# Key and value projections of an attention block: fp32 matmuls replaced by three fp32r passes

**Profile.** One profiled execution on the slowest core, in us unless ns is written; L12 is line 12 of the kernel. 1 busy time (PEld: TensorE's weight loads), 2 busy tenths in 40 slices (PEclk: granted clock), 3 DMA queues, 4 the chain that ended last, 5 costly groups with the idle time before them and its releaser, 6 DMA issues. The chain is left out here.

```text
span 1523.8 us, 20591 instructions
## 1 busy us (share of the span) xinstructions
PE 1312.7 (86%) x6142; PEld 919.6 (60%) x6142; DVE 1134.9 (74%) x2447; ACT 1019.9 (67%) x2052; POOL 427.4 (28%) x423
## 2 busy tenths in 40 slices
PE   7825982889999999999999999999999998858981
PEld 5624772456666666665665666666666565646771
DVE  6914664778889789798798888978969877645663
ACT  4714761367787777867868778787786786555770
POOL 4641555530220212203203113022120300271553
PEclk8957997779999999999999999999999999789996
DMA  8535652110101101101011010110110101125543
GB/s 301 197 116 190 227 174 65 28 31 17 39 14 41 36 14 41 31 17 46 9 39 43 9 39 18 37 40 11 42 35 12 41 12 67 40 71 189 194 158 92
DMA packets 81518, 107.45 MB, mean 71 GB/s; under 512 B 24217, under 2 KB 65875, under 8 KB 73970
## 3 DMA queue, kind: packets, MB, share of 16 engines
q1 hardware_dynamic: 75520, 97.69, 21.8%
q0 software_dynamic: 5888, 8.46, 1.7%
HBM read 62.63 MB, written 27.74 MB: 59 GB/s over the span
## 5 line engine op out<-in xcount | busy, mean ns | idle before, releaser
L1181 DVE TENSOR_TENSOR w_hi<-hbuf,w_hi 128x512 fp32r<-128x512 f32 (+3 forms) x640 | 418.7, 655 | 99.1 <-ACT w_hi L825 57.2
L823 ACT ACTIVATE hbuf<-bank 128x512 f32<-128x512 f32 (+3 forms) x640 | 343.4, 537 | 209.9 <-PE bank L1483 100.0
L825 ACT ACTIVATE w_hi<-bank 128x512 fp32r<-128x512 f32 (+3 forms) x640 | 340.9, 533 | 0.0
L1118 DVE TENSOR_REDUCE max_part<-bank 128x1 f32<-128x512 f32 x384 | 260.9, 683 | 23.8 <-PE bank L1435 20.7
L644 POOL DMA_INDIRECT y_parts<-xn,row_u x120 | 117.1, 976 | 137.0 <-DVE xn L951 108.9
L1115 DVE CUSTOM_DVE_ANT_0 bank<-bank,mask_qk 128x128 f32<-128x128 f32 (+3 forms) x256 | 125.2, 492 | 32.6 <-PE bank L1435 32.1
L685 POOL TENSOR_TENSOR k_cross_B<-qk_stage,k_rows_B 64x512 fp32r<-64x512 f32 x32 | 42.1, 1316 | 376.8 <-ACT k_rows_B L774 376.7
L1505 PE MATMUL bank<-w_hi,w_lo 128*65 128x512 f32 (+1 forms) x320 | 127.5, 398 | 17.2 <-DVE w_hi L1181 16.1
L1435 PE MATMUL bank<-w_lo,w_hi 65*128 65x512 f32 (+2 forms) x320 | 139.3, 451 | 1.5 <-DVE max_part L1118 1.0
L1482 PE MATMUL bank<-w_hi,w_lo 67*128 67x512 f32 (+1 forms) x320 | 125.3, 392 | 10.2 <-ACT w_hi L825 6.4
L757 ACT ACTIVATE hbuf<-bank,bias_cols 128x512 f32<-128x512 f32 x120 | 84.1, 701 | 74.7 <-issue 66.0
(11 more groups left out here) (216 smaller groups left out, 2781.5 us busy)
## 6 DMA issues: line engine op xcount, KB each, us to landing
w_hi<-w_split SPq DMA_DIRECT2D x17, 1024.0 KB
w_lo<-w_split SPq DMA_DIRECT2D x15, 1024.0 KB, 4.8
xnT<-x_sorted SPq DMA_DIRECT2D x30, 258.0 KB, 5.1
w_split<-split SPq DMA_DIRECT2D x6, 1024.0 KB, 7.8
qk_stage<-in_L_ffn_W SPq DMA_DIRECT2D x16, 256.0 KB, 5.8
qk_stage<-y_parts SPq DMA_DIRECT2D x16, 256.0 KB, 4.8
xnT_lo<-w_lo SPq DMA_DIRECT2D x8, 512.0 KB, 4.9
xnT_hi<-w_hi SPq DMA_DIRECT2D x8, 512.0 KB, 6.5
```

Source lines behind the costliest of these rows:

```text
L823: act.activation(prob[:, n % 2, 0:width], bank[n % 2][:, 0:width], ACT.Exp, scale=SCALE)
L825: act.activation(prob_hi[:, n % 4, 0:width], bank[n % 2][:, 0:width], ACT.Exp, scale=SCALE)\
L1118: dve.reduce_max(max_part[:, i, part:part + 1], src, axis=AX.X).then_inc(mx_read, 1)
L1181: dve.tensor_tensor(prob_lo[:, n % 2, 0:width], prob[:, n % 2, 0:width], prob_hi[:, n % 4, 0:width].bitcast(F32), ALU.subtract).then_inc(p ...
```

**Timings so far.**

- time, median of 3 runs: 1525.85 us (1524.97 to 1526.2)
- profiled execution, time / span: 1525.76 / 1523.8 us
- mean granted TensorE clock: 0.936 of full
- busy over the span: TensorE / VectorE / ScalarE / GpSimd: 1312.7 / 1134.9 / 1019.9 / 427.4 us
- busy in 420 to 540 us, same order: 115.91 / 101.27 / 93.23 / 24.02 us, clock 1.00
- busy in 260 to 300 us, same order: 27.51 / 30.46 / 13.13 / 17.77 us, clock 0.71
- L1408, key and query projections: 2 x 64 passes
- L1413, value projections: 256 passes

**Reference program.**

```python
x = x + 0.5 * ffn(layernorm(x))
x = x + attn(layernorm(x))
x = x + 0.5 * ffn(layernorm(x))
# ffn: 2 shared experts and the best 2 of 8 routed ones, hidden 512

def attn(x, w_kv_down, w_kv_up, w_q, w_out):    # 16 heads of 64, rank 128
    latent_kv = x @ w_kv_down                   # [2048, 128]
    k, v = split(latent_kv @ w_kv_up)           # 2048 x 1024 each
    q = x @ w_q
    att = softmax(causal(q @ k.T * 64 ** -0.5)) # for each head
    return (att @ v) @ w_out
```

**Modification.** Latents and the `w_kv_up` columns of a pair are held in high and low fp32r parts. ScalarE writes the latents' high part in place of the fp32 copy, VectorE subtracts for the low part, and GpSimd makes both parts of the weights once for each pair. Keys and values are then projected with `three_pass` (high x high, high x low, low x high); queries stay fp32. The latents move from `xn` to `split`, the buffer of the inverted sums to `xn`, and the loads of the first pair's weights are issued before the loads of the routed outputs.

```diff
--- before.py
+++ after.py
@@ -135,7 +135,6 @@
 
         resid = sb("resid", [P, TILES, P])
         xn = sb("xn", [P, TILES, P])
-        latT = xn[:].rearrange("p a c -> p (a c)")
         xnT = sb("xnT", [P, T])
         xnT_hi = sb("xnT_hi", [P, T], F32R)
         xnT_lo = sb("xnT_lo", [P, T], F32R)
@@ -143,7 +142,7 @@
 
         V1 = TILES * (DH + 1)
         w1_hi_flat = sb("w1_hi", [P, 2 * T + 2 * BANK], F32R)
-        w1_lo_flat = sb("w1_lo", [P, T + 2 * V1 + BANK], F32R)
+        w1_lo_flat = sb("w1_lo", [P, T + 2 * V1], F32R)
         split = sb("split", [P, 2, 4 * HID], F32R)
         v_B = sb("v_B", [P, 2 * V1], F32R)
 
@@ -188,6 +187,9 @@
         mask_kq = sb("mask_kq", [P, P], BF16)
         wdown = sb("wdown", [P, P])
         wpair = sb("wpair", [P, 3, P])
+
+        wkv_hi, wkv_lo = sb("wkv_hi", [P, 2, P], F32R), sb("wkv_lo", [P, 2, P], F32R)
+        lat_hi, lat_lo = split[:, 0, :], split[:, 1, :]
         wo_pair = sb("wo_pair", [P, C])
         q_rows_B, k_rows_B = sb("q_rows_B", [P, T], F32R), sb("k_rows_B", [P, T], F32R)
 
@@ -220,7 +222,7 @@
         raw = sb("raw", [P, 2, BANK])
         sums = sb("sums", [DH, 2, BANK // DH])
         inv_sums = sb("inv_sums", [DH, 2, BANK // DH])
-        inv_all = [w1_lo_flat[0:DH, T + 2 * V1:T + 2 * V1 + BANK].bitcast(F32),
+        inv_all = [xn[:].rearrange("p a c -> p (a c)")[0:DH, 0:BANK],
                    gate[:].rearrange("p a b c -> p (a b c)")[0:DH, 0:BANK]]
         product = raw
         yT = sb("yT", [P, T])
@@ -312,7 +314,8 @@
         o_copied, sums_spread, inverted = sem("o_copied"), sem("sums_spread"), sem("inverted")
         inv_gathered, inv_spread = sem("inv_gathered"), sem("inv_spread")
         h_mm, gelu_done, y_mm, y_added = sem("h_mm"), sem("gelu_done"), sem("y_mm"), sem("y_added")
-        lat_mm, lat_copied = sem("lat_mm"), sem("lat_copied")
+        lat_mm, lat_rounded, lat_split = sem("lat_mm"), sem("lat_rounded"), sem("lat_split")
+        wkv_rounded, wkv_split = sem("wkv_rounded"), sem("wkv_split")
         wpair_loaded = sem("wpair_loaded")
         wo_loaded, yT_cleared = sem("wo_loaded"), sem("yT_cleared")
         proj_mm, staged = sem("proj_mm"), sem("staged")
@@ -450,7 +453,6 @@
                     sp.wait_ge(b1T_ready, 1)
                     sp.dma_start(b_cols.rearrange("e p c -> p e c"), biases[:, S:ALL, :]).then_inc(b_saved, 16)
             load_units(0)
-            load_back(0)
 
             def load_wpair(pair):
                 at = pair * P
@@ -458,6 +460,9 @@
                 sp.dma_start(wpair[:, 0, :], w_kv_up[:, bass.ds(at, P)]).then_inc(wpair_loaded, 16)
                 sp.dma_start(wpair[:, 2, :], w_kv_up[:, bass.ds(at + HD, P)]).then_inc(wpair_loaded, 16)
 
+            load_wpair(0)
+            load_back(0)
+
             def duplicate(h, n):
 
                 lo, hi = HALF[h]
@@ -477,7 +482,6 @@
                 sp.dma_start(q_rows[h][at:at + 1, :].bitcast(F32), max_hi[:].bitcast(F32)).then_inc(rows_loaded, 16)
                 sp.dma_start(q_rows[h][at + 1:at + 2, :].bitcast(F32), max_lo[:].bitcast(F32)).then_inc(rows_loaded, 16)
 
-            load_wpair(0)
             duplicate("A", 0)
             max_rows("A", 0)
 
@@ -624,6 +628,14 @@
                 _, _, hi, lo = parts(split_at(e))
                 pool.tensor_tensor(lo, w2_raw(e), hi.bitcast(F32), ALU.subtract).then_inc(w2_lo_ready, 1)
 
+            def split_wkv(pair):
+                pool.wait_ge(wpair_loaded, 48 * pair + 48)
+                pool.tensor_copy(wkv_hi[:], wpair[:, 0:3:2, :]).then_inc(wkv_rounded, 1)
+                pool.wait_ge(wkv_rounded, pair + 1)
+                pool.tensor_tensor(wkv_lo[:], wpair[:, 0:3:2, :], wkv_hi[:].bitcast(F32), ALU.subtract)\
+                    .then_inc(wkv_split, 1)
+                pool.wait_ge(wkv_split, pair + 1)
+
             def scatter_x(f):
                 for k in range(TOP):
                     pool.wait_ge(placed, 3 * f + 1 + k)
@@ -664,6 +676,7 @@
             for i in range(ROUTED):
                 scatter_y(0, i)
             row_surroundings_A()
+            split_wkv(0)
             for g in range(GROUPS):
                 rstd(1, g)
             pool.wait_ge(ffn_added, GROUPS)
@@ -694,6 +707,8 @@
                 pool.wait_ge(v_lo_ready, V_STEPS * p + GROUPS + half + 1)
 
             def pair_body(p, last=False):
+                if not last:
+                    split_wkv(p + 1)
                 for m in range(PIECES):
                     split_lo("B", 2 * p + 1, m, p)
                 for half in range(len(V_SLOTS)):
@@ -793,7 +808,7 @@
                 if g + 1 < GROUPS:
                     copy_xnT(1, groups=[g + 1])
                 act.wait_ge(lat_mm, g + 1)
-                act.activation(latT[:, g * BANK:(g + 1) * BANK], bank[g][:], ACT.Copy).then_inc(lat_copied, 1)
+                act.activation(lat_hi[:, g * BANK:(g + 1) * BANK], bank[g][:], ACT.Copy).then_inc(lat_rounded, 1)
                 stage(0, 2 * g)
                 stage(0, 2 * g + 1)
             for k in range(PIECES, PROJ):
@@ -885,6 +900,12 @@
                     ins = dve.tensor_scalar(dst, resid[:, t, :], mean_var[:, t, 0:1], stat[:, 4, t:t + 1],
                                             ALU.subtract, ALU.mult)
                 ins.then_inc(xn_ready, 1)
+
+            def split_latents(g):
+                cols = slice(g * BANK, (g + 1) * BANK)
+                dve.wait_ge(lat_rounded, g + 1)
+                dve.tensor_tensor(lat_lo[:, cols], bank[g][:], lat_hi[:, cols].bitcast(F32), ALU.subtract)\
+                   .then_inc(lat_split, 1)
 
             def add_back(f, g):
 
@@ -1100,7 +1121,11 @@
                 stats(1, g)
                 if g:
                     apply(1, g - 1)
+                if g >= 2:
+                    split_latents(g - 2)
             apply(1, GROUPS - 1)
+            for g in range(GROUPS - 2, GROUPS):
+                split_latents(g)
             dve.wait_ge(yT_cleared, 1)
             link(dve.memset(max_part[:], -BIG))
 
@@ -1393,7 +1418,7 @@
             def project(pair, k):
 
                 if k == 0:
-                    pe.wait_ge(wpair_loaded, 48 * pair + 48)
+                    pe.wait_ge(wkv_split, pair + 1)
                 if k >= 2:
                     pe.wait_ge(staged, PROJ * pair + k - 1)
                 if k >= PIECES + 2:
@@ -1403,15 +1428,19 @@
                 if k == 0 and not (isinstance(pair, int) and pair == 0):
                     pe.wait_ge(staged, PROJ * pair)
                     pe.wait_ge(mx_read, MU * 2 * pair + CR_MX)
-                if k < PIECES:
-                    src = latT if k % 2 == 0 else xnT
-                    pe.matmul(proj_bank(k)[:], wpair[:, k % 2, :], src[:, k // 2 * BANK:(k // 2 + 1) * BANK],
-                              start=True, stop=True).then_inc(proj_mm, 1)
+                cols = slice(k // 2 * BANK, (k // 2 + 1) * BANK)
+                if k < PIECES and k % 2 == 0:
+                    three_pass(proj_bank(k)[:], wkv_hi[:, 0, :], wkv_lo[:, 0, :], lat_hi[:, cols], lat_lo[:, cols])\
+                        .then_inc(proj_mm, 1)
+                elif k < PIECES:
+                    pe.matmul(proj_bank(k)[:], wpair[:, 1, :], xnT[:, cols], start=True, stop=True)\
+                        .then_inc(proj_mm, 1)
                 else:
                     for t in range(GQ):
                         tile = GQ * (k - PIECES) + t
-                        ins = pe.matmul(proj_bank(k)[:, t * P:(t + 1) * P], latT[:, tile * P:(tile + 1) * P],
-                                        wpair[:, 2, :], start=True, stop=True)
+                        keys = slice(tile * P, (tile + 1) * P)
+                        ins = three_pass(proj_bank(k)[:, t * P:(t + 1) * P], lat_hi[:, keys], lat_lo[:, keys],
+                                         wkv_hi[:, 1, :], wkv_lo[:, 1, :])
                     ins.then_inc(proj_mm, 1)
 
             def max_chunk(h, n, c, pair=0):
@@ -1451,7 +1480,7 @@
                 if g >= 2:
                     for c in chunks_of(g - 2):
                         max_chunk("A", 0, c)
-                pe.wait_ge(lat_copied, g + 1)
+                pe.wait_ge(lat_split, g + 1)
                 project(0, 2 * g)
                 project(0, 2 * g + 1)
             for g in range(GROUPS - 2, GROUPS):
```

**Predicted.** The prediction took TensorE to set the pace in the attention pairs, and VectorE and the hand-offs to bound the first pair's prologue. 1525.85 + 9 (pairs) + 6 (prologue), a little less for overlap, gave 1539 us, range 1523 to 1546.

**Outcome.** New time over old: 1.0147, so slower.

The kernel takes 1547.91 us (1544.42 to 1551.66, 4 runs) against 1525.57 us before in the same comparison: 1.0147 times as long, 95% interval 1.0123 to 1.0171, or 22.3 us more (18.8 to 26.1 by the interval; single runs lie 7 us apart). The profiled execution took 1548.37 us, with a span of 1546.6 us. The forecast was slower, 1539 us, with a range from 1523 to 1546.

The account below looks back on a forecast made before the run.

Parts of the forecast that it names:

- Why a value group gets dearer: Value projections on TensorE: twelve load-bound fp32r passes at 0.12 us cost 1.44 us a group, 0.46 more, 1.8 a pair.
- The seven later pairs: TensorE in the attention pairs: values cost 1.8 us more, keys 0.5 less; net 1.3 a pair, about 9 over seven.
- The prologue: First pair's projections: VectorE's latent splits, about 0.66 us each, delay the first row-maximum reduction to near 291.8; plus 6 us.
- GpSimd's weight parts: GpSimd's weight splits: claimed off the path, as GpSimd waits for ScalarE most of the time; no cost added.
- the direction: Whole kernel: slower, chance 0.74; within 0.2% had 0.13 and faster 0.13.
- the 2 us that the forecast took off for overlap: Whole kernel: a little less than the sum of 1525.85, 9 and 6 us, for overlap, giving 1539 us.

**Why the time rose by 22 us where 13 were forecast.**

**The main cause is the value projections.** With the values alone put back to fp32, and all else of the change kept, the kernel took 1533.3 us in place of 1547.9: 14.6 of the 22 us. With three passes for keys and values in the last seven pairs alone it took 1539.7 us, and with the values of those pairs in fp32 too 1525.5: 14.2 us for seven pairs.

**Why a value group gets dearer: held.** A value group is four tiles of 128 columns. The forecast read fp32r passes of 128 columns, each with its own 128 columns to load, as bound by the load, at 0.12 us each, so that twelve cost more than eight fp32 passes. They take 0.11 us, 1.37 us a group against 0.95: 0.42 more, where the forecast had 0.46 (it took 0.98 for the fp32 group from the row of its loads, not from start to start). A kernel that loaded only 64 stationary columns, and so left out half of these values, ran its passes in 0.06 us; one that kept the load and streamed only 64 columns stayed at 0.11. The Trainium skill, "TensorE: Matmul & The Clock Gate", section "LDWEIGHTS (loading the stationary operand)", puts a load at the number of columns divided by 1.2 in ns. By it an estimate is 107 ns for 128 columns and 53 for 64; the trace agrees, with 0.11 and 0.06 us from pass to pass.

**The seven later pairs: held.** The forecast had 1.3 us a pair, about 9 in all. The second heads, in which the projections stand, grew from 64.4 to 65.6 us, 7.8 us in all, as 1.8 for the values less 0.6 for the keys. The keys save 0.15 us a group, where the forecast had 0.12, and all of it shows in these heads: TensorE was busy 63.4 of their 64.4 us.

**The prologue: the step that failed, in its size.** The forecast had 6 us, for VectorE's latent splits alone, on the ground that VectorE and the hand-offs bound this stage. It was 11.0 us (VectorE closed the first head's row maxima, its last work of the prologue, at 324.65 us, not 313.70), for two reasons:

- The start of VectorE's row-maximum reductions was forecast well (near 291.8, measured 291.91, 8.0 us later than before). The forecast charged only 6 us of this, since VectorE had done only 6 us of reductions by then before. But 7.7 us were still there when the first pair's value groups began (304.75 us against 297.03). The fourth group of keys waited on TensorE behind scoring passes that waited for those reductions, and then ran at a granted clock of 0.50. With four reductions moved ahead of the last latent split and nothing else changed, the row maxima came at 320.4 us and the one run took 1543.1 us; the clock was then full until 298 us, so how much of the 4.2 us was the wait and how much the clock isn't separated.
- The value passes of the first pair were priced at nothing there. They are on the chain, and at the lower clock: 24 passes take 5.0 us, from 304.75 to 309.76, up to the next scoring pass, where the 16 fp32 passes, at the same clock, took 3.3, from 297.03 to 300.30. From the start of the first of these groups to the row maxima it is 19.9 us with three passes, 16.7 before the change, and 16.5 with the values alone in fp32: 3.2 us more than before. VectorE and ScalarE wait for the value passes there.

With the first pair in fp32 and three passes for the keys, or the keys and values, of the rest the row maxima came at 312.6 and 313.7 us again, so the new order of the loads and the rest of the change cost nothing there.

**GpSimd's weight parts: a second step that failed.** The forecast put them off the path, at nothing, as GpSimd waits for ScalarE most of the time. GpSimd does wait, but its subtractions hold up VectorE's beside them. The first heads, which hold no projections, took 59.0 us as a rule in place of 58.7, 2.3 us more in sum, and they took 58.9 to 59.1 as a rule in every kernel that makes weight parts on GpSimd. With this work moved behind GpSimd's other work of the head they still took 59.0 us, and there the rows show it: in step with the kernel before up to that place, VectorE's 128-column subtraction then took 0.70 us beside GpSimd's, in place of 0.29, and 0.35 us stayed to the end of the head. In the last first head no weights are split, and it took 58.5 us before and 58.6 after. A kernel without this work on GpSimd wasn't run. This is also where most of the keys' saving went: with three passes for the keys of the later pairs alone the second heads took 4.3 us less in sum, the first heads 3.2 us more, and the kernel the same 1525.5 us as before.

The stretch behind the last row maxima was 1.7 us longer, within what all but equal code shows from kernel to kernel.

So the direction, the reason for it and the pairs' term were right. The time lay 1.9 us above the range because the prologue's term was 5 us too small, the first heads' 2.3 us were put at nothing, and the 2 us that the forecast took off for overlap were not had. That the miss was not larger is in part luck: the pairs' term, 9 us for 7.8, was too large.

**What to carry to other kernels.**

Price an fp32r pass by the longer of its load and its stream, as the passes here ran: 0.06 us with 64 columns to load and 128 to stream, 0.11 with 128 to load and 64 or 128 to stream, 0.23 with 128 to load and 512 to stream. Trading one fp32 matmul for three fp32r passes paid at 512 moving columns (0.70 against 0.85 us) and lost at 128 moving and 128 stationary (1.37 against 0.95 us for four tiles). Where a term is priced in the steady part of a kernel, ask for the same term in its prologue: the same passes stood there on the chain, and at the lower granted clock the dearer value group cost 0.87 us more in place of 0.42.

An engine that mostly waits is not free to use: GpSimd's weight splits, some 1.5 us in a pair, made the head 0.3 us longer through VectorE, in both places that were tried.

When a new step joins an engine's list, put it where the engine would have idled. VectorE stood 3.6 us before one latent split with finished scoring passes waiting for it; four reductions in that gap gave 4 us back, in one run.

**What the runs showed of the hardware.**

A VectorE subtraction of 128x128 takes 0.29 us alone. Where it starts while a GpSimd subtraction runs, it ended only after GpSimd's: in the kernel before (timeline of all engines)

```profile
445.27 1.28 POOL L685 TENSOR_TENSOR k_cross_B<-qk_stage,k_rows_B 64x512 fp32r<-64x512 f32 x1 [0.51 <-ACT k_rows_B L774]
...
445.60 1.10 DVE L1181 TENSOR_TENSOR w_hi<-hbuf,w_hi 128x128 fp32r<-128x128 f32 x1
```

and with the later keys alone, where the same step starts between two of GpSimd's,

```profile
442.72 1.57 POOL L706 TENSOR_TENSOR k_cross_B<-qk_stage,k_rows_B 64x512 fp32r<-64x512 f32 x1
...
444.33 0.29 DVE L1211 TENSOR_TENSOR w_hi<-hbuf,w_hi 128x128 fp32r<-128x128 f32 x1 [0.53 <-ACT w_hi L854]
444.37 1.40 POOL L706 TENSOR_TENSOR q_cross_B<-qk_stage,q_rows_B 64x512 fp32r<-64x512 f32 x1
```

The first ends at 446.70, just after GpSimd's end at 446.55. The second starts 0.04 us ahead of GpSimd's next subtraction and takes 0.29 us; GpSimd's takes 1.40 us, where the one behind it takes 1.27. The Trainium skill, "SBUF — State Buffer", section "SBUF: two separate sides", describes a port pair shared by VectorE and GpSimd as an exclusive lock that blocks the loser for a whole instruction; these rows agree.
